# A graph layer in front of a mixture of experts: strips of 512 rows instead of 1024, with diagonal blocks kept on chip

## The edit

Steps become strips of 512 rows, eight of them. `Plan` writes one script of events (x loads, preparations, row pieces, block loads, splits, degree chains, products, evictions, and the elementwise tail of a strip), and every engine walks it.

- Row sums: only what lies right of the diagonal block is loaded row-major, in pieces of up to 2048 columns. The diagonal block is summed from its transposed load like those left of it. VectorE makes both halves of these sums; GpSimd makes none.
- The preparation (normalise, transpose, x w) is done by strips: three before the first product, the other five between the first products. y is kept once, in float32, in the rows of the accumulator; z is split from it, and an eviction adds d y.
- The order of products is new; each run of blocks of one strip is a group in one of two accumulators. In the end the exponential and the relu are made on ScalarE, x is added on VectorE, and transposes and logits stand between products. The last block is multiplied in two halves.
- Square roots by an integer guess and three Newton steps on VectorE, instead of ScalarE's Sqrt and one step.
- Eight weight matrices instead of six are loaded and split before the layer ends.
- Loops over products are unrolled.

```diff
-EARLY = 6
+EARLY = 2 * RING
+NATURAL = [t + 1 for t in range(NB)]
+    def scripted(self, blocks, head, tail):
+        end = self.mult[-1].n
...
+        for unit, g in zip(self.units, self.ending[:-1]):
+            e = max(g.blocks[-1].n + 2, e + 2)
+            d = max(e + 1, d + 2)
+            for kind, n in (("exp", e), ("relu", e + 1), ("x2", d), ("norm", d + 1), ("turn", d + 2),
+                            ("turned", d + 4), ("logit", d + 4)):
+                after.setdefault(min(n, end), []).append((kind, unit))
...
+        def multiply(b):
+            out.extend(before.get(b.n, []))
+            if b.diagonal and not b.sums:
+                out.append(("load", b))
+            if b.diagonal and b.i < 3:
+                out.extend([("split", b), ("z", b.i), ("product", b)])
+            elif b.diagonal:
+                out.extend([("z", b.i), ("split", b), ("product", b)])
+            else:
+                out.extend([("load", b), ("split", b), ("product", b)])
+            out.extend(after.get(b.n, []))
...
     @block.gpsimd
...
+        for unit in units:
+            if unit.u + 2 < len(units):
+                load_x(units[unit.u + 2])
+            pool.wait_ge(xh_ready, unit.u + 1)
+            pool.dma_start(of_unit(rows, unit), xh[:, unit.u % 2, 0:unit.count, :]
+                           ).then_inc(rows_stored[unit.u % 2], 16)
         for n in range(EARLY):
             weights.low_part(pool, n, early[n])
...
     @block.vector
...
+        def inverse_root(out, a, r, tmp, ready=None):
+
+            step(dve.tensor_scalar(r.bitcast(I32), a.bitcast(I32), -0.5, GUESS, ALU.mult, ALU.add))
+            for n in range(3):
+                step(dve.scalar_tensor_tensor(tmp, r, -0.5, r, ALU.mult, ALU.mult))
+                step(dve.tensor_tensor(tmp, tmp, a, ALU.mult))
+                last = dve.scalar_tensor_tensor(r if n < 2 else out, tmp, 1.5, r, ALU.add, ALU.mult)
+                if n < 2 or not ready:
+                    step(last)
             if ready:
                 last.then_inc(ready, 1)
...
         def sum_block(b):
             dve.wait_ge(raw_loaded[b.slot], 16 * b.load)
+            near, far, out = raw[:, b.slot, 0:2, :], raw[:, b.slot, 2:4, :], sum_v[:, b.i % 2, :, :]
+            if b.older_sum:
+                dve.wait_ge(summed_v, b.older_sum)
+                step(dve.tensor_tensor(out, out, near, ALU.add))
+                dve.tensor_tensor(out, out, far, ALU.add).then_inc(summed_v, 1)
...
+        for kind, b in plan.script:
+            if kind == "prep":
+                prepare(b)
+            if kind == "load" and b.sums:
+                sum_block(b)
+            if kind == "split":
+                a_low_part(b)
+            if kind == "z":
+                degrees(b)
+                z_low_part(b)
...
     @block.tensor
...
+        def column_sums(t):
+            pe.wait_ge(summed_v, plan.sums_by[t])
...
+        for kind, b in plan.script:
+            if kind == "prep":
+                transposes(2 * b)
+                transposes(2 * b + 1)
+                y_tiles(2 * b)
+                y_tiles(2 * b + 1)
+            if kind == "z" and NATURAL[b]:
+                column_sums(b)
+            if kind == "product":
+                product(b)
```

More of the change, by code:

```diff
@@ L40 @@
 WIDTHS = dict(ident=P, before=P, lane=P, tile=SLOTS, expert=E, step=NT, column=CW, row=1)
[L43 to L77, removed]
 def const_slices():
@@ L97, in step, with __init__ @@
         self.eng.wait_ge(self.sem, self.n)
+class Piece:
+    def __init__(self, t, runs):
+        self.t, self.runs = t, runs
+        self.width = runs[0][2]
 class Block:
[L103 to L110, removed]
@@ L113, in blocks_of, with __init__ @@
[L113 to L127, removed]
-    return out
+    def __init__(self, i, j):
+        self.i, self.j = i, j
+        self.diagonal = i == j
+        self.sums = j < NATURAL[i]
+        self.first = self.closes = False
@@ new lines, with __init__, pieces_of @@
+class Group:
+    def __init__(self, i, blocks, whole, ends):
+        self.i, self.blocks, self.whole, self.ends = i, blocks, whole, ends
+class Unit:
+    def __init__(self, u, tile, count):
+        self.u, self.tile, self.count = u, tile, count
+def pieces_of(t):
+    at, width = NATURAL[t] * BW, N - NATURAL[t] * BW
+    tiles = [t * SUB + r for r in range(SUB)]
+    out = []
+    while width >= SLOT // 2 + BW:
+        big = min(SLOT, width)
+        out += [Piece(t, [(n, at, big)]) for n in tiles]
+        at, width = at + big, width - big
+    if width:
+        together = max(1, SLOT // width)
+        out += [Piece(t, [(n, at, width) for n in tiles[k:k + together]]) for k in range(0, SUB, together)]
+    return out
@@ new lines, with __init__, numbered @@
+class Plan:
+    def __init__(self):
+        blocks = {(i, j): Block(i, j) for i in range(NB) for j in range(NB)}
+        self.pieces = [pieces_of(t) for t in range(NB)]
+        fill = {1: (0, [1]), 2: (1, [2])}
+        order = [(0, 0)]
+        runs = {t: [(t, j) for j in range(t + 1)] for t in range(NB)}
+        groups = [Group(t, [blocks[k] for k in runs[t]], True, t == NB - 1) for t in range(NB)]
+        head, tail = {}, {}
+        for t in range(1, NB):
+            head[t] = [(t, t - 1)]
+            if t - 1 in fill:
+                i, js = fill[t - 1]
+                head[t] += [(i, j) for j in js]
+                groups.append(Group(i, [blocks[i, j] for j in js], False, False))
+            if t >= 2:
+                head[t].append((t, t - 2))
+            tail[t] = [(t + 1, j) for j in range(t - 1)] if t + 1 < NB else [(0, j) for j in range(2, NB - 1)]
+            order += head[t] + tail[t] + [(t, t)]
+        ends = [(0, [7]), (6, [7]), (5, [6, 7]), (4, [5, 6, 7]), (3, [4, 5, 6, 7]), (1, [3, 4, 5, 6, 7]),
+                (2, [3, 4, 5, 6, 7])]
+        for i, js in ends:
+            order += [(i, j) for j in js]
+            groups.append(Group(i, [blocks[i, j] for j in ((2, 3, 4, 5, 6, 7) if i == 0 else js)], False, True))
+        self.mult = [blocks[k] for k in order]
+        assert len(set(order)) == NB * NB
+        for n, b in enumerate(self.mult):
+            b.n = n
+        for g in groups:
+            g.blocks.sort(key=lambda b: b.n)
+        self.groups = sorted(groups, key=lambda g: g.blocks[-1].n)
+        taken = {}
+        for n, g in enumerate(self.groups):
+            g.n = n
+            g.blocks[0].first, g.blocks[-1].closes = True, True
+        for g in sorted(groups, key=lambda g: g.blocks[0].n):
+            free = [k for k in range(2) if k not in taken or taken[k].blocks[-1].n < g.blocks[0].n]
+            free.sort(key=lambda k: taken[k].n if k in taken else -1)
+            g.buf = free[0]
+            g.before = taken.get(g.buf)
+            taken[g.buf] = g
+            for b in g.blocks:
+                b.group = g
+        self.ending = [g for g in self.groups if g.ends]
+        self.units = [Unit(u, g.i * SUB, SUB) for u, g in enumerate(self.ending[:-1])]
+        tile = self.ending[-1].i * SUB
+        self.units += [Unit(len(self.units) + q, tile + q * YT, YT) for q in range(SUB // YT)]
+        self.script = self.scripted(blocks, head, tail)
+        self.numbered()
+    def scripted(self, blocks, head, tail):
+        end = self.mult[-1].n
+        before, after = {}, {}
+        for g in self.groups:
+            if g is not self.ending[-1]:
+                before.setdefault(min(g.blocks[-1].n + 2, end + 1), []).append(("evict", g))
+        e = d = 0
+        for unit, g in zip(self.units, self.ending[:-1]):
[4 more added lines that the diff above has]
+                after.setdefault(min(n, end), []).append((kind, unit))
+        out = []
+        def multiply(b):
[9 more added lines that the diff above has]
+            out.extend(after.get(b.n, []))
+        for t in range(NB):
+            d = blocks[t, t]
+            if t == 0:
+                p = self.pieces[0]
+                out += [("x", 0), ("first", 0)] + [("load", d)] * d.sums + [("prep", 0)]
+                for k, piece in enumerate(p):
+                    out.append(("piece", piece))
+                    if k in (2, 5):
+                        out.append(("x", 1 + k // 3))
+                    if k in (4, 7):
+                        out.append(("prep", 1 + k // 6))
+                multiply(d)
+                continue
+            early = {1: (3, 4), 2: (5, 6, 7)}.get(t, ())
+            if t < 3 and d.sums:
+                out.append(("load", d))
+            pieces, front = list(self.pieces[t]), [blocks[k] for k in head[t]]
+            each = -(-len(pieces) // len(front)) if pieces else 0
+            for b in front:
+                multiply(b)
+                for piece in pieces[:each]:
+                    out.append(("piece", piece))
+                    if early:
+                        out.append(("x", early[0]))
+                        out.append(("prep", early[0]))
```

(299 more changed lines are left out.)

571 lines of the change are left out of this document (121 added, 450 removed).

## What the kernel has to compute

```python
def graph(x, adj, w):                      # x: normalised rows
    A = adj + eye(4096)
    d = rsqrt(sum(A, axis=1))
    A_hat = A * d[:, None] * d[None, :]
    return elu((A_hat @ x) @ w)

x = x + graph(layernorm(x), adj, w)
x = x + experts(layernorm(x))              # 8 experts, top 2 of gate logits
```

## Where the time went without the edit

| | before |
|---|---|
| time, median of 3 runs (lowest to highest) | 935.28 us (933.92 to 937.64) |
| span of the profiled execution | 929.2 us |
| TensorE matmuls busy | 726.0 us (78%) |
| VectorE busy | 640.7 us (69%) |
| ScalarE busy | 367.9 us (40%) |
| GpSimd busy | 370.4 us (40%) |
| DMA moved | 165.59 MB |

### One profiled run, no edit

How to read it: one execution, slowest core, us unless ns; L and a number is a source line. 1 busy time by engine, 2 the same in 40 slices (tenths; PEclk the granted TensorE clock), 3 DMA queues, 4 the chain that set the end, 5 groups by cost and what they waited for, 6 DMA issues and landing times. The chain is left out here.

```text
span 929.2 us, 15648 instructions
## 1 busy us (share of the span) xinstructions
PE 726.0 (78%) x5340; PEld 678.7 (73%) x5341; DVE 640.7 (69%) x931; ACT 367.9 (40%) x559; POOL 370.4 (40%) x260
## 2 busy tenths in 40 slices
PE   2664997998999999998999141269999999999900
PEld 2554997998999999998898141248878888888700
DVE  5997757589754899857676859945555555555546
ACT  2569676562454333443543522312222222222223
POOL 2471230037000455027764824535555555555400
PEclk9997997999999999998999555579999999999955
DMA  9679897785467554465552343222222222222169
GB/s 334 233 272 355 326 391 286 272 337 206 166 228 274 195 195 166 159 226 182 182 194 78 114 148 106 108 86 69 73 66 73 69 72 69 68 69 71 58 214 340
DMA packets 58048, 165.59 MB, mean 178 GB/s; under 512 B 5968, under 2 KB 31824, under 8 KB 49552
## 3 DMA queue, kind: packets, MB, share of 16 engines
q1 hardware_dynamic: 45872, 138.98, 41.3%
q0 software_dynamic: 7776, 21.77, 7.5%
q10 hardware_dynamic: 4352, 4.20, 1.3%
HBM read 147.23 MB, written 17.69 MB: 177 GB/s over the span
## 5 line engine op out<-in xcount | busy, mean ns | idle before, releaser
L802 PE MATMUL ps_prod<-w1r,w2l 128*128 128x256 f32 (+1 forms) x2048 | 378.9, 287 | 33.4 <-DVE w1l L616 19.3
L802 PEld LDWEIGHTS ps_prod<-w1r,w2l 128*128 128x128 f32 x2048 | 325.6, 195 | 35.7 <-issue 17.3
L802 PE MATMUL ps_prod<-w1l,w2l 128*128 128x256 f32 (+1 forms) x1024 | 292.6, 286 | 0.0
L586 DVE TENSOR_TENSOR w2l<-raw,w2l 128x2048 fp32r<-128x2048 f32 x64 | 155.3, 2429 | 80.4 <-ACT w2l L398 79.5
L802 PEld LDWEIGHTS ps_prod<-w1l,w2l 128*128 128x128 f32 x1024 | 199.7, 195 | 0.0
L398 ACT ACTIVATE w2l<-raw 128x2048 fp32r<-128x2048 f32 x64 | 122.4, 1913 | 167.0 <-PE ps_prod L802 167.0
L1249 POOL DMA_INDIRECT parts<-yo,dst x71 | 70.1, 987 | 116.2 <-DVE yo L1306 115.8
L1276 ACT ACTIVATE hr<-ps_ht 128x512 fp32r<-128x512 f32 x71 | 42.4, 597 | 117.6 <-PE ps_ht L1363 117.6
L1355 PE MATMUL ps_o<-w2r,hr 128*128 x284 | 85.5, 301 | 4.1 <-issue 2.5
L1241 POOL DMA_INDIRECT xg<-rows,ids x71 | 69.0, 972 | 33.3 <-PE ps_xt L1343 15.8
L1355 PE MATMUL ps_o<-w2l,hr 128*128 x284 | 80.3, 283 | 0.0
(11 more groups left out here) (151 smaller groups left out, 1243.9 us busy)
## 6 DMA issues: line engine op xcount, KB each, us to landing
raw<-adj_in SPq DMA_DIRECT2D x64, 1024.0 KB, 4.9
raw<-adj_rows_in SPq DMA_DIRECT2D x40, 1024.0 KB, 6.8
y<-parts SPq DMA_DIRECT2D x32, 256.0 KB, 8.8
b1a<-w_in SPq DMA_DIRECT2D x10, 512.0 KB, 3.5
acc<-x_in SPq DMA_DIRECT2D x4, 1024.0 KB, 11.5
rows<-sum_v SPq DMA_DIRECT2D x16, 256.0 KB, 2.4
out<-acc ACTq DMA_DIRECT2D x16, 256.0 KB, 5.8
z<-x_in POOLq DMA_DIRECT2D x12, 256.0 KB, 3.2
```

What stands on the lines that cost most here:

```text
L586: dve.tensor_tensor(al[:, k, :, :], raw[:, b.slot, :, :], ar[:, k, :, :].bitcast(F32), ALU.subtract).then_inc(a_low, 1)
L802: last = pe.matmul(ps_prod[:, strip, i, :], lhs, rhs, start=(half == 0 and i % 2 == 0 and sub == 0 and q == 0), stop=(half == 1 and sub == ...
```

## Forecast, written ahead of the run

TensorE was taken to bound the graph layer once its products run, VectorE the opening. 143 + 321 + 45 + 15 + 8 + 32 = 564 us, 16 later than before, less about 2 in the next stage, made 949 us, range 915 to 977.

## Measured

New time over old: 1.0889, so slower.

The kernel after takes 1018.7 us (median of four runs, 1015.68 to 1020.51), the kernel before 934.7 us beside it: 1.0889 times as long, 95% interval 1.0854 to 1.0924, 84 us. The forecast of 949 us had the direction, not the size. The profiled execution has a span of 1018.4 us, 89.2 us more than before.

What follows compares the result with a forecast made beforehand.

Steps and rivals of the forecast that it cites:

- the wait at the diagonals: From the fourth strip on, TensorE waits for degree chain, z scaling, high and low part: with sums about 9 us, five times.
- the other blocks at 5.73 us each: Graph layer products: 48 matmuls of 0.119 us per block, whatever their order; the 56 blocks after the opening take 321 us.
- 245 us for the middle: From 8 to 43 blocks: products at 5.73 us per block, 200 us, plus five diagonal waits with column sums, 45 us.
- the opening's 143 us: Until eight blocks are done, VectorE's preparations, splits, sums and three degree chains add up to about 143 us.
- The end of the products: Blocks after the middle at 5.73 us each, with row logits about 15 us and VectorE's late elementwise tail about 8.
- the statistics and low parts behind the last product: After the last product, about 12 us of statistics, then eight GpSimd low parts at 2.5 us before the handover: 32 us.
- What follows the handover: The next stage, with two weights fewer to handle, gives back about 2 us.
- the row-major loads: In the graph layer, the change was said to remove a quarter of the row-major adjacency.
- The other side: Strongest faster case: preparations overlap loads, eight blocks done at 120 us, diagonal waits near 4 us: 901 us; faster, chance 0.25.

## Afterwards

### Why the prediction was wrong in size

**The slower kernel has two causes of about the same size: the wait at the diagonals and a longer opening.** With the column sums of strips 3 to 7 (counted from 0) two products earlier, the degrees and z one product earlier and the diagonal's split ahead of them, and nothing else changed, the kernel took 967.3 us instead of 1018.7: 51 of the 84 us. At each of those diagonals TensorE stood still for 8.15 to 8.26 us, since the column sums that start the degree chain come in its own queue behind the product that could have hidden the chain. The opening, until eight of the 64 blocks are done, took 190.2 us instead of 135.4, 54.8 us more; with the opening alone put back to the manner of the kernel before, the kernel took 997.6 us, 21 us less. The end of the layer and the handover give back 15.6 us.

**The wait at the diagonals was forecast, and its mechanism was right**: 9 us five times, the column sums included. It measured 10.1 us in the traced case, 1.84 of column sums and 8.2 of waiting.

**What the diagonals cost beyond the wait was left out.** The prediction took the other blocks at 5.73 us each throughout. But in each wait the granted clock fell from 2.4 to 1.2 GHz, and the first products after it ran at half pace (26 matmuls in 5.4 us, later 45 in 5.2 us). Undoing the diagonals took 37.8 us of waits and 12.5 us of slower products out of the middle, the stretch from 8 to 43 blocks. Short waits at other products, 7 us in sum, stood in no term either. So 245 us for the middle (200 of products, 45 of waits and column sums) became 274.4. The Trainium skill, page "TensorE: Matmul & The Clock Gate", section "HAM oscillation — how this bites in real kernels", describes idle gaps between bursts that leave the next burst at the lower clock; this trace agrees in kind (8.2 us idle, then 5.4 us at a granted clock of 0.53). Its reckoning, half of the time at the lower level as extra time, would give an estimate of 33 us from the 66 us that the mean clock of the middle stands for. The runs give 12.5 us, and they decide: in the traced diagonal about half of the low stretch was idle.

**The step that failed most is the opening's 143 us.** The prediction added up what VectorE does until eight blocks are done, with a wait for TensorE in each preparation, as if nothing else could hold VectorE up. It took 190.2 us, with VectorE busy for 99.7 of them: the 143 us left room for 43 us of waits, and there were 90. Additions (1.2 us), splits (2.3) and small steps (0.16) came out as forecast, the normalisations at 0.41 us instead of 0.7. VectorE waited 38.2 us for high parts and 30.3 us for the copies of a preparation, which ScalarE makes in one queue with the row sums. The longest wait, 13.7 us, is the diagonal split of strip 1, which ScalarE came to only after two preparations and the rest of that strip's row sums. With preparations first and the row sums of three strips among them, as in the kernel before, eight blocks were done at 171.7 us and the kernel took 997.6 us; with row sums cut to 128 columns, 171.4 us and 1003.4 us; with the preparations moved alone, 188 us and 1013.8 us, which the noise hardly sets apart from 1018.7.

**What held.** The end of the products came out at 138.3 us, forecast 143; the statistics and low parts behind the last product at 35.5 us, forecast 32, with eight low parts of 2.3 us on GpSimd as the last thing that the handover waits for. These two stretches are together 15.6 us shorter than before, and the only ones of the layer that the change improves. What follows the handover gained 1.0 us, forecast 2. One reading was off without touching the sum: the row-major loads fell from 40 of 1024 KB to the worth of 28, by three tenths and not a quarter.

**The other side** was 901 us, with eight blocks done at 120 us and diagonal waits near 4 us. Neither came. With both parts undone the kernel took 945.1 us, 1.0101 times the kernel before; there eight blocks were done 35.8 us later than before, and the stretches behind gave back 20.

**What stays open.** Of the opening's 54.8 us, 18.5 were undone by putting it back to the manner of the kernel before. The trace of that run says where the other 36 lie, not what each part of the change adds. Some 20 lie in front of the first product, which starts at 108.2 us instead of 87.8; there TensorE waited 25.0 us for the low parts of the preparations' copies, 1.7 in the kernel before. Some 16 lie behind it, of which the two further degree chains of 512 rows (the kernel before has one chain per 1024 rows) held up TensorE for 5.4 us each. That preparing 512 rows at a time causes the first part is argued, not shown.

### What to carry to other kernels

When one engine's small job starts a chain that its own next large job needs, its place in that engine's queue sets the wait: put it ahead of the work that can cover the chain, two products here, and the splits of those products ahead of the chain on the other engines. A stretch in which no engine is full cannot be costed by adding up the busiest engine's work; follow the queue of each engine in order and ask at every handover what stands in front. In this kernel a wait of 8.2 us on TensorE was charged twice, once as idle time and once as half-speed products behind it (26 matmuls in 5.4 us, where 45 took 5.2 us).

### What was unexpected of the hardware

The lower clock behind a wait of 8.2 us lasted into the products: 5.4 us at a granted clock of 0.53, then 1.00. In the middle this took TensorE's busy time for 1762 matmuls to 226.2 us, against 213.7 us for 1763 without the waits.

VectorE's additions of 128x1024 elements took 2.50 us on average in the kernel before, in which GpSimd made the other half of the same sums, and 1.22 to 1.23 us in the kernel after, where GpSimd is idle in that time: VectorE makes both halves in about the time of one. Two pairs of additions from the timelines of VectorE and GpSimd in the kernel before:

```profile
111.56 3.43 DVE L559 TENSOR_TENSOR sum_v<-sum_v,raw 128x1024 f32<-128x1024 f32 x1
122.65 1.23 DVE L559 TENSOR_TENSOR sum_v<-sum_v,raw 128x1024 f32<-128x1024 f32 x1
```

```profile
110.39 3.53 POOL L341 TENSOR_TENSOR sum_p<-sum_p,raw 128x1024 f32<-128x1024 f32 x1 [4.10 <-DMA raw<-adj_in]
122.69 3.44 POOL L341 TENSOR_TENSOR sum_p<-sum_p,raw 128x1024 f32<-128x1024 f32 x1 [3.98 <-DMA raw<-adj_in]
```

Where VectorE's addition began first it took 1.23 us; where GpSimd's was already at work it took 3.43 us and ended 1.07 us after GpSimd's. The Trainium skill, page "SBUF — State Buffer", section "SBUF: two separate sides", says that a VectorE instruction with two SBUF inputs and a GpSimd instruction that reads SBUF take a shared port pair in turn, each for its whole instruction; these rows agree with that.
